# First attention pass with heads in pairs on two row halves of TensorE, stacks built whole in DRAM, and a new order of work on every engine

### What is the reference?

```python
# B = 8 batches, S = 512 tokens, DM = 256, NH = 16 heads, D = 16
x = x + xattn(layernorm(x), ctx, ctx, mask, Wq, Wk, Wv, Wo, inv_temp)    # 16 heads over 64 keys, top 32 kept
h = layernorm(x)
hn = layernorm(h) * ln1_g + ln1_b
q = (hn @ wq + bq).reshape(b, s, NH, D).transpose(0, 2, 1, 3)            # k and v alike
scores = einsum('bhqd,bhkd->bhqk', q, k) / sqrt(D)
attn = softmax(scores)
o = einsum('bhqk,bhkd->bhqd', attn, v)
h = h + (o @ wo + bo)
hn2 = layernorm(h) * ln2_g + ln2_b
idx = argmax(hn2 @ gate_w + gate_b)                                      # one of 8 experts per token
h = h + (relu(hn2 @ w1[idx] + b1[idx]) @ w2[idx] + b2[idx])
x = x + h
```

### What was edited?

Pairs of heads, stacks and order.

Of a pair of heads the even one now lies in rows 0 to 63 of `qs`, `ks` and `kd`, the odd one in rows 64 to 127. The first pass multiplies only the 64 rows that a head has, and takes the two heads in turn, into two banks; before, each matmul ran over 128 rows, of which 64 held data. The second pass still runs over all 128 rows; the row with the maxima is row 64 for even heads and row 0 for odd ones. DRAM now holds the whole stacks (`q_d`, `k_d`, `kd_d`): a projection is stored in four transfers instead of one, and a group's stacks are read in six transfers instead of thirteen, the one that cleared the row of maxima gone; the maxima go out in two transfers instead of one. The order on every engine is new, read from written-out tables for the first, the second, the middle and the last batch and for the expert part, in place of one table that was shifted and stretched by batch.

```diff
-PLACE = { True: (-114.397, ((112.239, 0.7762), ... )), False: (127.259, ... ) }
-AT = { ... }
+FIRST = { ... }
+SECOND = { ... }
+STEADY = { ... }
+LAST = { ... }
+AT = (FIRST, SECOND) + (STEADY,) * (B - 3) + (LAST,)
+WHEN = { ... }
 def due(b, kind, n=0):
-    first, shift, stretch = PLACE[kind in X_PART][0], *PLACE[kind in X_PART][1][b]
-    return b * PERIOD + first + shift + stretch * (AT[kind][n] - first)
+    if kind == "fs":
+        return b * PERIOD + AT[b][kind][n // 2] + n % 2 * 1e-5
+    return b * PERIOD + AT[b][kind][n]
...
-STACK, KEYS = 16 * 9, 16 * 4
+STACK, KEYS, MAXIMA = 16 * 4, 16 * 2, 16 * 2
+MAX_ROW = (4 * D, 0)
+SPOT = (0, 2, 1, 3)
+STACKED, KEYED = (0, 0, 1, 1), (0, 1, 0, 1)
...
-        parts_d = dram("parts_d", (4, NH * D, S))
-        diff_d = dram("diff_d", (2, NH * D, S // 2))
+        q_d = dram("q_d", (NH, 4 * D, S))
+        k_d = dram("k_d", (NH, 4 * D, S))
+        kd_d = dram("kd_d", (NH, 4 * D, S // 2))
...
             def parts_store(b):
-                    sp.dma_start(dst.rearrange("j p s -> p j s"), src.bitcast(F32)).then_inc(parts_stored[which], 16)
+                    dst = (q_d, k_d, kd_d)[which]
+                    src = diff if name == "d" else parts[:, which, :, :]
+                    for r, part in enumerate(STACKED if name == "q" else KEYED):
+                        sp.dma_start(dst[mt * HP:(mt + 1) * HP, D * r:D * r + D, :], src[:, part, :].bitcast(F32))\
+                          .then_inc(parts_stored[which], 16)
...
             def stack_load(b, g):
-                for r, part in enumerate((0, 0, 1, 1)):
-                    sp.dma_start(qs[D * r:D * r + D, sl, :].bitcast(F32), rows(part)).then_inc(stack_loaded[slot], 16)
-                for r, part in enumerate((0, 1, 0, 1)):
-                    sp.dma_start(kd[D * r:D * r + D, 4 * (g % 2):4 * (g % 2) + 4, :].bitcast(F32), diff_rows(part))\
-                      .then_inc(stack_loaded[slot], 16)
-                sp.dma_start(qs[4 * D:4 * D + 1, sl, :].bitcast(F32).rearrange("o h (t c) -> o (h t) c", c=P),
-                             zrow[:, :]).then_inc(stack_loaded[slot], 16)
+                for odd in range(2):
+                    r = slice(4 * D * odd, 4 * D * odd + 4 * D)
+                    sp.dma_start(qs[r, sl.start + 2 * odd:sl.start + 2 * odd + 2, :].bitcast(F32),
+                                 q_d[4 * g + odd:4 * g + 4:2, :, :].rearrange("h r s -> r h s")).then_inc(stack_loaded[slot], 16)
+                for odd in range(2):
+                    r = slice(4 * D * odd, 4 * D * odd + 4 * D)
+                    sp.dma_start(kd[r, 4 * (g % 2) + 2 * odd:4 * (g % 2) + 2 * odd + 2, :].bitcast(F32),
+                                 kd_d[4 * g + odd:4 * g + 4:2, :, :].rearrange("h r s -> r h s")).then_inc(stack_loaded[slot], 16)
...
             def first_pass(b, g):
-                for n in range(16):
-                    t, h = n // 4, n % 4
+                for n in range(0, 16, 2):
+                    t = n // 4
                     yield due(b, "fs", 16 * g + n)
...
-                    o = fr_slot(b, "fs", 16 * g + n)
-                    left, key = qs[:, 4 * slot + h, t * P:(t + 1) * P], 4 * (g % 2) + h
-                    mm(o[:, 0:S // 2], left, ks[:, key, 0:S // 2])
-                    mm(o[:, S // 2:S], left, kd[:, key, :]).then_inc(fr_full, 1)
+                    pair_ = [(fr_slot(b, "fs", 16 * g + n + odd), slice(4 * D * odd, 4 * D * odd + 4 * D), SPOT[n % 4 + odd])
+                             for odd in range(2)]
+                    for o, r, h in pair_:
+                        mm(o[:, 0:S // 2], qs[r, 4 * slot + h, t * P:(t + 1) * P], ks[r, 4 * (g % 2) + h, 0:S // 2])
+                    for o, r, h in pair_:
+                        mm(o[:, S // 2:S], qs[r, 4 * slot + h, t * P:(t + 1) * P], kd[r, 4 * (g % 2) + h, :])\
+                            .then_inc(fr_full, 1)
...
             def layer1():
+                at = iter(WHEN["layer1"])
                 for n in range(ETILES):
                     q = n % 2
                     for half in range(2):
-                        yield slot_due(n, 1.85 * half)
+                        yield next(at)
```

More of the change, by code:

```diff
@@ L51 @@
 PERIOD = 122.515
[L52 to L55, removed]
-}
[L57 to L61, removed]
-}
@@ L65 @@
[L65 to L83, removed]
[23 rows of a table removed]
-    "VWo": (7.332, 8.061, 21.936, 32.146),
[26 rows of a table removed]
-    "st_x": (-15.912, 3.065),
[38 rows of a table removed]
+FIRST = {
+    "M": (-144.1246, -101.4848, -81.3022, -58.5485),
+    "Mo": (-131.9311, -72.312, -21.4413, 13.946),
+    "st_x": (-87.3755, -47.7351),
[15 rows of a table added]
+    "VWo": (102.0567, 122.1258, 123.7181, 123.7281),
+    "mg": (130.9381, 162.4024, 183.4672, 189.2879),
+    "th": (132.5655, 165.4836, 183.5897, 190.4469),
+    "m_": (136.158, 167.0351, 184.2457, 190.8866),
+    "sh": (58.2718, 113.4283, 153.7821, 197.0104),
+    "em": (89.5535, 142.1965, 155.3863, 199.1851),
+    "ex": (94.6114, 137.9281, 151.711, 177.3369),
+    "hs": (100.9484, 152.6177, 163.2827, 200.944),
+    "pw": (124.5962, 153.8739, 198.6917, 225.5195),
+    "s1_": (156.6021, 179.9641, 187.2435, 194.7056),
+    "dn": (157.8571, 181.343, 187.3333, 198.0596),
+    "rd": (160.4338, 182.0055, 188.5326, 199.7307),
+    "pT": (146.9672, 147.5636, 156.1056, 157.4142, 176.1835, 176.1935, 185.0715, 188.0232),
+    "po": (141.9683, 142.8077, 151.0805, 151.0905, 178.3891, 178.6748, 182.7827, 185.2143),
+    "av": (153.0155, 169.5189, 178.2466, 189.8911),
+    "x1_": (183.2576, 191.9547, 196.4887, 212.2379),
+    "yb": (183.5455, 192.1812, 201.8391, 213.4544),
+    "ys": (53.9322, 107.105, 174.9411, 212.6253),
+    "ya": (185.0442, 192.9496, 202.6216, 216.8289),
+    "yy": (177.249, 180.1959, 197.9302, 250.7004),
+    "yn": (179.6283, 180.2565, 196.5, 200.0849),
+    "ho": (182.2319, 192.944, 199.2533, 203.5602),
+    "yt": (183.8075, 189.1512, 205.248, 209.056),
+    "yf": (193.2321, 205.1321, 234.7176, 235.6986),
+    "ps": (121.3526, 130.1391, 130.1491, 203.8298, 204.3593, 210.7621),
+    "sk": (146.2509, 185.588, 248.7218, 265.2309),
+    "yo": (198.5729, 229.179, 247.1581, 269.6358),
+    "sl": (157.8433, 168.0488, 252.7461, 264.446),
+    "pl": (225.0237, 225.0337, 227.9079, 236.7503, 237.335, 243.6942),
+    "ph": (218.7439, 219.2789, 221.2746, 227.6376, 227.6476, 240.1383),
+    "proj": (209.8794, 209.8894, 213.4056, 214.0353, 230.0654, 238.2765),
[58 rows of a table added]
+}
@@ new lines @@
+SECOND = {
+    "klk": (-79.6706,),
+    "klv": (-3.6641,),
+    "xl": (-194.9119, -104.4412),
+    "M": (29.1973, 36.9401, 40.6934, 43.2982),
+    "Mo": (23.5939, 46.2971, 47.8876, 50.0378),
+    "st_x": (17.6121, 80.9051),
[15 rows of a table added]
+    "VWo": (87.8435, 101.5568, 103.2048, 104.1492),
+    "mg": (90.499, 111.6433, 145.8851, 162.3666),
+    "th": (92.382, 111.7882, 148.623, 162.5408),
+    "m_": (94.7013, 113.8729, 149.1193, 162.8768),
+    "sh": (110.1281, 121.0659, 131.9622, 155.0554),
+    "em": (115.2904, 122.0009, 150.2904, 165.9966),
+    "ex": (82.7191, 112.729, 134.44, 157.5462),
+    "hs": (116.3967, 128.0602, 152.2757, 176.339),
+    "pw": (121.4897, 133.0916, 157.1516, 182.0582),
+    "s1_": (104.2706, 121.3652, 155.0019, 167.2279),
+    "dn": (108.3355, 123.6994, 155.2129, 167.921),
+    "rd": (109.532, 123.9946, 160.2501, 167.9327),
+    "pT": (103.551, 103.561, 130.6987, 131.3459, 156.9579, 157.3217, 169.4992, 169.8638),
+    "po": (106.1899, 106.1999, 140.5476, 150.1397, 157.9479, 162.4025, 171.6606, 172.4529),
+    "av": (111.4702, 153.8363, 161.6521, 176.5517),
+    "x1_": (126.4024, 162.2975, 171.4569, 174.4077),
+    "yb": (141.1296, 163.2199, 171.7146, 176.3986),
+    "ys": (140.5446, 154.7867, 185.6921, 246.0384),
+    "ya": (143.127, 164.7482, 173.4396, 176.5328),
+    "yy": (150.2986, 167.539, 211.7772, 232.7885),
+    "yn": (152.042, 168.842, 180.0221, 191.3615),
+    "ho": (155.026, 173.0761, 185.1256, 205.4649),
+    "yt": (154.5407, 174.1149, 182.7745, 192.9534),
+    "yf": (150.0704, 181.7743, 191.8333, 201.7215),
+    "ps": (172.4239, 173.5627, 176.5895, 209.5529, 210.4673, 210.5862),
+    "sk": (177.757, 188.1023, 239.4611, 260.1211),
+    "yo": (155.4073, 188.7113, 223.2877, 257.4239),
+    "sl": (178.3391, 208.1025, 218.7662, 257.8878),
+    "pl": (211.0796, 211.9722, 223.7293, 229.3368, 230.0416, 237.5751),
+    "ph": (210.6516, 210.752, 219.3812, 223.4272, 228.2249, 237.7889),
+    "proj": (211.7922, 214.5101, 223.1131, 226.7066, 228.3484, 237.6537),
[58 rows of a table added]
+}
@@ new lines @@
+STEADY = {
+    "klk": (-83.7745,),
+    "klv": (-31.1303,),
+    "xl": (11.4171, 21.2286),
+    "M": (16.7941, 19.5983, 35.958, 37.5874),
+    "Mo": (27.862, 28.055, 41.4355, 41.6239),
+    "st_x": (43.9243, 53.911),
[15 rows of a table added]
+    "VWo": (62.7555, 65.2216, 75.302, 87.2545),
+    "mg": (73.5366, 102.2601, 147.3516, 158.982),
+    "th": (76.4578, 102.7907, 147.5165, 159.5172),
```

(180 more changed lines are left out.)

70 lines of the change are left out of this document (31 added, 39 removed), and 445 rows, old and new, of tables (AT, FIRST, LAST, SECOND).

### What did one profiled run look like?

One profiled execution on the slowest core, in us unless ns is written; L12 is line 12 of the kernel. 1 busy time (PEld: TensorE's weight loads), 2 busy tenths in 40 slices (PEclk: granted clock), 3 DMA queues, 4 the chain that ended last, 5 costly groups with the idle time before them and its releaser, 6 DMA issues.

```text
span 1359.9 us, 27238 instructions
## 1 busy us (share of the span) xinstructions
PE 1279.9 (94%) x7170; PEld 923.3 (68%) x7170; DVE 951.7 (70%) x6175; ACT 855.3 (63%) x2061; POOL 642.7 (47%) x777
## 2 busy tenths in 40 slices
PE   6878899999999999999999999999879999999997
PEld 5445566567566656756666675764735899999996
DVE  3887997996998799699879969982563345322221
ACT  2434497787868878796886978787666422222221
POOL 2557454456355345634635562471210555555552
PEclk9998899999999999999999999999898999999999
DMA  5210751554185176328517533743772464346552
GB/s 194 85 56 16 171 94 34 133 126 94 64 164 95 40 148 133 81 75 153 101 34 181 101 78 91 150 90 92 155 162 93 144 217 152 117 139 234 183 180 77
DMA packets 103138, 160.66 MB, mean 118 GB/s; under 512 B 34178, under 2 KB 57352, under 8 KB 98632
## 3 DMA queue, kind: packets, MB, share of 16 engines
q1 hardware_dynamic: 86760, 106.52, 35.4%
q0 software_dynamic: 16224, 52.40, 11.4%
HBM read 161.82 MB, written 46.53 MB: 153 GB/s over the span
## 4 chain that ended last, share of the span: by engine, by line
PE 68%; DVE 11%; ACT 3%; issue 3%; POOL 2%; DMA 2%; SPq 0%; DVEq 0%; ACTq 0%; POOLq 0%
PE fr L687 21%; PE xs L687 14%; PE xs L982 10%; PE ob L1000 10%; PE ob L888 7%; DVE over L1411 2%; PE xs L690 2%; ACT pt L1157 2%; PE fr L690 2%; DMA xyf<-xy_d 2%; DVE nhi L1322 1%; DVE nh L1325 1%; DVE lo L1324 1%; DVE lo L1321 1%; ACT over L1167 1%
## 5 line engine op out<-in xcount | busy, mean ns | idle before, releaser
L1157 ACT ACTIVATE pt<-fr 128x512 f32<-128x512 f32 x512 | 277.5, 619 | 30.6 <-PE fr L687 27.7
L1411 DVE CUSTOM_DVE_ANT_0 over<-fr,over 128x256 f32<-128x256 f32 x512 | 198.9, 418 | 80.7 <-ACT over L1167 73.5
L1167 ACT ACTIVATE over<-fr 128x256 f32<-128x256 f32 x512 | 180.0, 391 | 62.0 <-PE fr L687 54.1
L687 PE MATMUL fr<-qs,ks 128*128 128x512 f32 x512 | 189.8, 455 | 4.0 <-DVE nmax L1411 1.4
L687 PE MATMUL fr<-ks,qs 128*128 128x256 f32 x512 | 173.3, 355 | 13.4 <-DVE nmax L1411 6.0
L1721 POOL TENSOR_TENSOR m<-m,e 128x1024 f32<-128x1024 f32 x32 | 75.8, 2370 | 185.0 <-DVE m L1347 185.0
L1226 ACT ACTIVATE mid<-xs,w1s 128x128 f32<-128x128 f32 x156 | 44.5, 368 | 164.0 <-PE xs L982 164.0
L982 PEld LDWEIGHTS xs<-znT,w1s 128*128 128x128 f32 x1248 | 145.3, 192 | 2.6 <-ACT znT L1214 0.8
L982 PE MATMUL xs<-znT,w1s 128*128 128x128 f32 x1248 | 146.6, 275 | 0.0
L687 PEld LDWEIGHTS fr<-qs,ks 128*128 128x128 f32 x512 | 88.0, 190 | 83.6 <-issue 49.7
L1000 PE MATMUL ob<-w2s,mid 128*128 128x256 f32 x624 | 142.4, 380 | 0.6 <-DVE ot L1657 0.6
(11 more groups left out here) (217 smaller groups left out, 2793.7 us busy)
## 6 DMA issues: line engine op xcount, KB each, us to landing
parts_d<-parts SPq DMA_DIRECT2D x32, 512.0 KB, 4.2
ks<-parts_d SPq DMA_DIRECT2D x128, 128.0 KB, 4.1
qs<-parts_d SPq DMA_DIRECT2D x128, 128.0 KB, 4.6
xy_d<-xy SPq DMA_DIRECT2D x32, 256.0 KB, 3.9
kd<-diff_d SPq DMA_DIRECT2D x128, 64.0 KB, 4.6
xyf<-xy_d SPq DMA_DIRECT2D x32, 256.0 KB, 4.5
rows_d<-row SPq DMA_DIRECT2D x32, 256.0 KB, 3.9
diff_d<-diff SPq DMA_DIRECT2D x16, 256.0 KB, 2.5
```

What stands on the lines that cost most here:

```text
L687: return pe.matmul(o, l, r, start=first, stop=last)
L1157: act.activation(pt[:, t % 2, h, :], fr_bank(b, "st", 16 * g + n)[:, :], ACT.Exp, scale=D ** -0.5)\
L1167: act.activation(over[:, (16 * g + n + 64 * b) % NREL, :], fr_bank(b, "fs", 16 * g + n)[:, S // 2:S], ACT.Relu)\
L1411: v.tensor_tensor_reduce(rest, fr_bank(b, "fs", 16 * g + n)[:, 0:S // 2], rest, 1.0, -BIG, ALU.add, ALU.max, nmax[:, g % 2, 4 * h + t:4 * ...
```

### How long did it take before?

| | |
|---|---|
| time, median of 3 runs | 1359.22 us (1358.85 to 1367.31) |
| the profiled execution: time, span | 1361.64 us, 1359.9 us |
| PE busy / PEld busy | 1279.9 us (94%) / 923.3 us (68%) |
| DVE busy | 951.7 us (70%) |
| ACT busy | 855.3 us (63%) |
| POOL busy | 642.7 us (47%) |
| DMA moved | 160.66 MB, 118 GB/s mean |
| chain that ended last | PE 68%, DVE 11%, ACT 3%, issue 3% |

### What happened to the run time?

Slower: a run takes 8.4% more time than it did.

The changed kernel takes 1477.61 us (median; 1474.64 to 1480.21), the kernel before 1363.16 us beside it: 1.084 times the time, 95% interval 1.079 to 1.089. It is slower by 114 us.

What follows compares the result with a forecast made beforehand. TensorE sets the pace until VectorE, at 95%, bounds a middle batch at 114 us. Six batches give 48 us, following stretches some 15, the first batch 5: 1359 - 68, about 1291 us, between 1240 and 1330.

Steps and rivals of the forecast that it cites:

- TensorE's shorter first pass: First pass of a middle batch: two heads on row halves run side by side, 38.4 us falls to 20 to 24.
- The step that failed: Transfers over the kernel: fewer on the reading side, DRAM writes grow, room is left; no time charged.
- a DMA share of 0.53: DMA engines in a middle batch: a share of 0.53 was said to leave room for the growing DRAM writes.
- the first pass's price: TensorE in the first pass: 21.3 + 17.1 = 38.4 us per batch, 0.6 us for each head and query tile.
- filled to 95%: VectorE in middle batches: its 108.6 us of work stay and fill 95% of a batch, 114 us, 8 us saved.
- TensorE's own need: TensorE in a middle batch: about 103 to 106 us needed if row halves overlap nearly as well as column groups.
- gain 5 us at the start: First batch: its own order tables may give 5 us.
- leave the expert part alone: Expert part: it keeps its matmuls; no gain or loss was counted there.
- The way to end slower: First pass: halves don't overlap, TensorE needs 120 us, two-bank waits cost 0.1 us per 256 pairs: 1385 us; slower 0.08.

### Why was the prediction wrong: the transfers, taken for free, set the change of batch?

The change put two heads side by side on row halves, built whole stacks in DRAM and reordered every engine. The forecast was 1291 us, from TensorE's shorter first pass; the kernel took 1477.6 us, 1.084 times the 1363.2 us before.

**The main cause is the path of the stacks through DRAM.** Built up from the kernel before, the ratios are: new order alone 1.015; with the layout on two row halves and its transfers 1.040; with the pairs of matmuls 1.047; with whole stacks stored by four transfers per projection, the changed kernel, 1.084. Layout, transfers and stacks thus make 6.2 of the 8.4 points, about 84 of 114 us; the order makes 1.5 points, about 20 us; the pairs make 0.7 points, no more than the noise, and gain nothing. Put alone into the kernel before, the whole stacks took 1437.0 us, 1.050 times its time. An extra store with the same bytes took 1387.7 us, 1.015 times, so the bytes are the smaller part of that.

**The step that failed: the transfers were put at nothing, because the reads are fewer and a DMA share of 0.53 leaves room.** The share was a mean over a batch. The transfers matter most in one place, between a batch's projections and its first pass, and there the kernel before had no such room: its DMA share was 1.07 and 1.09 in the two windows from 610 to 630 us. In that place twelve stores now hold the in-order DMA queue for 13.2 us, where three took under 2 us. The reads of stacks and residual rows come behind. A read of residual rows issued at 410.8 us was used at 420.3, VectorE stood 4.96 us for it, and TensorE 3.69 us for VectorE. In the kernel before TensorE was busy for all of such a change of batch (600 to 630 us). Full DMA engines alone are not the reason: after the change their share there is lower, 0.70 to 0.91. How the waits at the changes of batch add up to the whole loss was not traced; over the run TensorE's idle time rose by 64 us and its busy time by 49.

**The pairs do run side by side, but the first pass's price was too high, and so was the saving.** The first pass was priced at 38.4 us of TensorE per batch, to fall to 20 to 24 us; the same sum of busy times fell to 23.6. But in such a sum a matmul counts in full although it overlaps its neighbours: the groups of TensorE in that stretch of the kernel before add up to 161.2 us, and TensorE was busy for 119.9. Two heads over all rows took 0.56 us from start to start in the kernel before where nothing waited (508.55 to 509.11), not the 1.2 us of that sum; over the 65 places of its trace where the four matmuls of two heads stand alone in a row without a wait, the mean is 0.66 us. A pair on row halves takes 0.44 us at full clock (412.72 to 413.16) and 0.69 at half clock (437.98 to 438.67); over 92 such places the mean is 0.47 us. By these two means, an estimate, TensorE saves some 6 us per batch, where 14 to 18 were forecast. TensorE's timeline, first in the kernel before, then in the changed one:

```profile
508.55 0.36 PE L687 MATMUL fr<-ks,qs 128*128 128x256 f32 x1
508.75 0.28 PE L687 MATMUL fr<-kd,qs 128*128 128x256 f32 x1
508.87 0.28 PE L687 MATMUL fr<-ks,qs 128*128 128x256 f32 x1
508.99 0.28 PE L687 MATMUL fr<-kd,qs 128*128 128x256 f32 x1
509.11 0.40 PE L687 MATMUL xs<-bias_m,top 128*128 128x512 f32 x1
```

```profile
412.72 0.39 PE L1081 MATMUL fr<-ks,qs 64*128 64x256 f32 x2
412.94 0.28 PE L1081 MATMUL fr<-kd,qs 64*128 64x256 f32 x2
413.16 0.51 PE L1081 MATMUL fr<-parts,minus 128*128 128x256 f32 x2
...
437.98 0.58 PE L1081 MATMUL fr<-ks,qs 64*128 64x256 f32 x2 [0.68 <-DVE nmax L1821]
438.33 0.45 PE L1081 MATMUL fr<-kd,qs 64*128 64x256 f32 x2
438.67 0.58 PE L1081 MATMUL fr<-ks,qs 64*128 64x256 f32 x2
```

The Trainium skill, page "TensorEngine Tiling (Array Packing)", section "Key Properties", says that different tiles can load weights and multiply in parallel. The trace agrees: two matmuls on row halves together fill 0.39 us, where one over all rows fills 0.36. What TensorE saved did not shorten the run either. With the layout on two row halves and each part stored once, pairs took 131 us off the busy times of the pass's two groups, and the run was no shorter (1.047 times the kernel before, against 1.040 with one head at a time over all rows): TensorE's total busy time and total idle time stayed as they were (1308.5 and 1316.6 us, 115.8 and 116.8 us), while the mean clock fell from 0.961 to 0.935.

**VectorE was not filled to 95%.** It was to set a batch of 114 us. In a stretch of 130 us it is busy for 103.4, and its idle time ahead of the maxima grew from 80.7 to 136.9 us in the whole run. A busy sum bounds a batch from below; it doesn't say that the engine can be kept fed across the change of batch. (TensorE's own need came out as 103 to 106 us; 119.9 less 14.4 to 18.4 is 101.5 to 105.5. Nothing hangs on this slip, as VectorE's 114 us was the bound.)

**The clock makes the stalls dearer.** Behind TensorE's waits of 3.69 and 1.08 us, which ended at 421.2 and 423.5 us, the granted clock was 0.50 (1.2 GHz) from 425 to 440 us. The mean clock was 0.980 before and 0.926 after; with two levels, 1 and 0.5, that is 2 x (1 - 0.980) x 1359.9 = 54 us at half clock before, and 218 us after. The Trainium skill, page "TensorE: Matmul & The Clock Gate", section "HAM oscillation — how this bites in real kernels", tells of matmuls that wait for DMA and resume at half rate, and counts half of the throttled time as lost. By that rule the clock would hold up to 82 us of the loss, an estimate and an upper bound, since TensorE also waits within those spells. The trace agrees on the order of events, the waits first and the half clock behind them. But raising the clock does not win the time back: with each matmul of the first pass issued twice the mean clock of the executions rose (0.934 to 0.948, against 0.922 to 0.928), and the time rose from 1477.6 to 1510.5 us.

**The new order was to gain 5 us at the start and leave the expert part alone.** In the changed kernel the attention starts 5.4 us later than before. With the new order alone it started 3.5 us earlier and then lost 16.3 us in the attention and 21.8 us behind it, where TensorE stood seven times ahead of layer 1 of the experts, 15.6 us in all. With pairs and stacks the new order was better than the old one (1.084 against 1.103 times the kernel before).

**The way to end slower was named for the wrong reason.** It was row halves that don't overlap, with waits on two of four banks, at 1385 us. They overlap. Two banks at a time did cost something: over all rows and in the new order 1403.1 us (1.026 times the kernel before), against 1390.9 us (1.015) with one bank at a time.

What stays open: which property of the transfers costs most beside the bytes (their number and the time that the queue takes to issue them, or the reads into two row halves).

### What carries over to other kernels?

Before work is taken off a busy engine, look at the place where it waits for data that it needs next, and price the stores, the queue and the reads there; a mean DMA share tells nothing of such a place. One in-order queue makes a late store delay every read behind it, also those that have nothing to do with it. The busy time of a group of matmuls is not what TensorE would save without it: overlapping neighbours count in full, so measure from start to start. A gain on one engine is worth what the next engine in the chain lets through, and idle time that it opens can be followed by a lower clock for the work behind it.
